# A four-layer graph network on one core: where VectorE's two-input operations in the sort, the first neighbour sum and the attention read from

**Trace summary.** The page is one execution under the profiler, slowest core; times in us unless marked ns, Lnnn a source line. Parts: engine busy times, 40 slices in busy tenths (PEclk is TensorE's granted clock), DMA queues, the critical chain, the costliest instruction groups (busy, mean ns, idle before and its releaser), DMA issues. The chain is left out here.

```text
span 9534.4 us, 121953 instructions
## 1 busy us (share of the span) xinstructions
PE 4706.1 (49%) x20884; PEld 3548.1 (37%) x20885; DVE 3963.1 (42%) x12018; ACT 1818.2 (19%) x5072; POOL 6589.0 (69%) x6566
## 2 busy tenths in 40 slices
PE   0000046654655566785555553555555555255554
PEld 0000034443544445343444332444444444244443
DVE  7782045454311113335666665222222221555554
ACT  0000000000100001214555553000000000255552
POOL 2787777777577774677777772677767777277771
PEclk9999987777777777897777776777777777655555
DMA  1001044445333333233333342333343334233333
GB/s 49 2 3 35 2 133 149 151 150 133 113 104 105 104 104 82 101 134 103 101 100 102 99 99 62 103 105 105 105 93 105 105 105 99 70 78 79 77 80 69
DMA packets 432724, 880.93 MB, mean 92 GB/s; under 512 B 147558, under 2 KB 251492, under 8 KB 425444
## 3 DMA queue, kind: packets, MB, share of 16 engines
q0 software_dynamic: 276352, 607.67, 25.0%
q1 hardware_dynamic: 156004, 269.31, 8.3%
HBM read 767.69 MB, written 108.83 MB: 92 GB/s over the span
## 5 line engine op out<-in xcount | busy, mean ns | idle before, releaser
L540 POOL DMA_INDIRECT g_rows<-h,g_idx x1664 | 1638.5, 985 | 560.4 <-issue 506.2
L598 PE MATMUL g_part<-g_rows,g_hot 128*128 128x257 f32 (+1 forms) x3328 | 1225.1, 548 | 902.7 <-DMA g_rows<-h,g_idx 898.9
L598 PEld LDWEIGHTS g_part<-g_rows,g_hot 128*128 128x128 f32 x3328 | 933.8, 288 | 1162.0 <-issue 953.2
L1033 POOL DMA_INDIRECT k_x<-l_rows,l1a_idx x832 | 934.0, 1123 | 268.0 <-issue 251.0
L1033 POOL DMA_INDIRECT k_x<-l_rows,l3a_idx x832 | 837.8, 1007 | 371.5 <-issue 235.9
L211 POOL DMA_INDIRECT rec_dst<-so_rec_ring,so_addr_ring x781 | 825.1, 1056 | 385.8 <-issue 240.0
L540 POOL DMA_INDIRECT l2d_rows<-support,l2d_idx x832 | 788.5, 948 | 386.1 <-issue 252.5
L540 POOL DMA_INDIRECT l2r_rows<-support,l2r_idx x832 | 788.7, 948 | 279.5 <-issue 252.5
L1168 PE MATMUL l1a_part<-k_x,l1a_hot 128*128 128x264 f32 x1664 | 658.0, 520 | 548.9 <-DVEq L1361 352.9
L598 PE MATMUL l2r_part<-l2r_rows,l2r_hot 128*128 128x256 f32 x1664 | 605.8, 543 | 456.3 <-DMA l2r_rows<-support,l2r_idx 456.3
L598 PE MATMUL l2d_part<-l2d_rows,l2d_hot 128*128 128x256 f32 x1664 | 599.8, 539 | 462.4 <-DMA l2d_rows<-support,l2d_idx 462.4
(11 more groups left out here) (416 smaller groups left out, 7965.8 us busy)
## 6 DMA issues: line engine op xcount, KB each, us to landing
g_keyrow<-edge_keys SPq DMA_DIRECT2D x104, 512.0 KB, 3.9
l_rows<-l1p_out SPq DMA_DIRECT2D x49, 1056.0 KB
g_rows<-h,g_idx POOLq DMA_INDIRECT x1664, 2.8
l1a_local_row<-edge_locals SPq DMA_DIRECT2D x52, 512.0 KB
l3a_local_row<-edge_locals SPq DMA_DIRECT2D x52, 512.0 KB
k_x<-l_rows,l1a_idx POOLq DMA_INDIRECT x832
l2d_rows<-support,l2d_idx POOLq DMA_INDIRECT x832, 2.7
l2r_rows<-support,l2r_idx POOLq DMA_INDIRECT x832, 2.7
```

The source lines that it names most:

```text
L540: pool.indirect_dma_start(out=rows[:, j, u, 0:width], out_offset=None, in_=table, in_offset=bass.IndirectOffsetOnAxis(ap=idx[:, j, u:u + 1 ...
L598: nc.tensor.matmul(flat(part[:, bass.ds(buckets[u] % RUNS, 1), 0:cols]), hot[:, j, u, :], rows[:, j, u, 0:cols], start=False, stop=True, s ...
L1033: pool.indirect_dma_start(out=rows[:, slot * GA + u, :], out_offset=None, in_=table, in_offset=bass.IndirectOffsetOnAxis(ap=idx[:, j, u:u ...
```

**Starting point.**

| what | value |
| --- | --- |
| median of 3 runs | 9540.3 us |
| the profiled execution's own time | 9536.19 us |
| its span | 9534.4 us |
| GpSimd (POOL) busy | 6589.0 us, 69% of the span |
| VectorE (DVE) busy | 3963.1 us, 42% |
| TensorE (PE) busy | 4706.1 us, 49% |
| ScalarE (ACT) busy | 1818.2 us, 19% |
| the clear of `sums` (L1373) | 2 of 11.06 us |
| one scalar one-hot of 128 columns, g0 (L619) | 0.30 us, 832 in 177.3 us |

**Computes.**

```python
h = relu(layernorm(x)); x = x + L0(h)   # two SAGE convolutions: nbr_mean @ w_l.T + x @ w_r.T + b
h = relu(layernorm(x)); x = x + L1(h)   # relational attention, 8 relations, 8 heads of 32
h = relu(layernorm(x)); x = x + L2(h)   # sum of alpha[rel] * support over both directions
h = relu(layernorm(x)); x = x + L3(h)   # attention, 2 heads of 64, then a linear layer

# the attention (L1 and L3 alike in this)
scores = leaky_relu(el[src] + er[dst], 0.2)
w = exp(scores - segment_max(scores, dst)[dst])
out = segment_sum((w / segment_sum(w, dst)[dst])[..., None] * h[src], dst)
```

**Patch.** In the sort the running sum is written to PSUM and the masked copy reads it from there; the second order is numbered in two halves of 391 columns instead of one stretch of 782. In the first sum the one-hots of the ranks are made by eight compares with a scalar per partition instead of one compare of two inputs, and so are the one-hots of l3a (16 per group instead of 2 compares). In both attentions ScalarE writes the weights a second time, into free columns of a PSUM bank, and the weighing reads them there. The clear of `sums` moves from VectorE to a DMA ahead of the other loads on its queue.

```diff
--- before.py
+++ after.py
@@ -127,7 +127,6 @@
         pads = box.sb("pads", [P, T, 4], I32)
         onesw = box.sb("onesw", [P, CE], BF16)
         match = box.sb("match", [P, CE])
-        run = box.sb("run", [P, CE])
         pos = box.sb("pos", [P, CE])
         posi = box.sb("posi", [P, CE], I32)
         slot_t = box.sb("slot_t", [P, CE], I32)
@@ -151,8 +150,9 @@
         rec_ring = box.sb("rec_ring", [P, SG, 4], I32)
         addr_ring = box.sb("addr_ring", [P, SG], I32)
         ps_tot = box.ps("ps_tot", [P, 512])[:, 0:NB]
-        ps_low = box.ps("ps_low", [P, 512])[:, 0:NB]
-        ps_nT = box.ps("ps_nT", [P, 512])[0:NB, 0:1]
+        counts = box.ps("counts", [P, 512])
+        ps_low, ps_nT = counts[:, 0:NB], counts[0:NB, 2 * NB:2 * NB + 1]
+        run = box.ps("run", [P, 512])
         ps_ends = box.ps("ps_end", [P, 512])
         ps_end, ps_before = ps_ends[0:NB, 0:1], ps_ends[0:NB, 1:2]
         ps_bk = box.ps("ps_bk", [P, 512])[:, 0:T // 2]
@@ -317,11 +317,11 @@
                             begin = start[:, bass.ds(i * U + u, 1)]
                             nc.vector.tensor_scalar(match[:, a:b], bucket[:, a:b], c.iota[:, bass.ds(i * U + u, 1)], None, ALU.is_equal)
                             dve.drain()
-                            nc.vector.tensor_tensor_scan(run[:, a:b], onesw[:, a:b], match[:, a:b], begin, ALU.mult, ALU.add)
+                            nc.vector.tensor_tensor_scan(run[:, 0:b - a], onesw[:, a:b], match[:, a:b], begin, ALU.mult, ALU.add)
                             dve.drain()
-                            nc.vector.copy_predicated(pos[:, a:b], match[:, a:b].bitcast(I32), run[:, a:b])
+                            nc.vector.copy_predicated(pos[:, a:b], match[:, a:b].bitcast(I32), run[:, 0:b - a])
                             if b < CE:
-                                nc.vector.tensor_copy(begin, run[:, b - 1:b])
+                                nc.vector.tensor_copy(begin, run[:, b - a - 1:b - a])
                             dve.drain()
                     nc.vector.tensor_copy(posi[:, a:b], pos[:, a:b])
                     dve.drain()
@@ -388,7 +388,8 @@
                 tile_buckets(0, by_dst)
 
                 place(1, todo[:, 0:CE, :])
-                number(0, CE)
+                number(0, CE // 2)
+                number(CE // 2, CE)
                 row(todo[:, 0:EC, 4], P, 0, EC)
                 row(todo[0:EREST, EC:CE, 4], EREST, EC, CE)
                 dve.drain().then_inc(todo_ready, 1)
@@ -651,10 +652,9 @@
                                                        ALU.is_lt, ALU.add, accum_out=rank[:, h, u:u + 1])
                     last.then_inc(ranks_made, 1)
                     dve.drain()
-                    nc.vector.tensor_tensor(
-                        place[h][:, :, :], c.iota[:, :].rearrange("p (o n) -> p o n", o=1).broadcast_to([P, G, P]),
-                        rank[:, h, :].rearrange("p (u o) -> p u o", o=1).broadcast_to([P, G, P]),
-                        ALU.is_equal).then_inc(places_made, 1)
+                    for u in range(G):
+                        last = nc.vector.tensor_scalar(place[h][:, u, :], c.iota[:, :], rank[:, h, u:u + 1], None, ALU.is_equal)
+                    last.then_inc(places_made, 1)
 
                 def keep(k, h):
                     dve.wait_ge(permuted, k + 1)
@@ -973,12 +973,13 @@
         ps_turn = box.ps("ps_turn", [P, 512])
         ps_tile = box.ps("ps_tile", [P, 512])
         ps_top = box.ps("ps_top", [P, 512])
+        ps_weight = ps_top[:, 3 * P:3 * P + TH].rearrange("p (u h) -> p u h", h=H)
         part = box.ps("part", [P, BANKS + 1, 512])
         names = ("held", "ready", "staged", "hot_made", "hotb_made", "hotT_made", "near_spread", "scored", "turned", "scanned",
                  "turned_back", "split", "delivered", "topped", "top_spread", "lowered", "weighed", "fell", "shrunk",
-                 "follows_made", "messages", "summed", "eased", "seen", "emptied")
+                 "follows_made", "messages", "summed", "eased", "seen", "emptied", "cleared")
         (held, ready, staged, hot_made, hotb_made, hotT_made, near_spread, scored, turned, scanned, turned_back, split,
-         delivered, topped, top_spread, lowered, weighed, fell, shrunk, follows_made, messages, summed, eased, seen, emptied) = (
+         delivered, topped, top_spread, lowered, weighed, fell, shrunk, follows_made, messages, summed, eased, seen, emptied, cleared) = (
             box.sem(n) for n in names)
         landed = [box.sem(f"landed{h}") for h in range(ring)]
         row_in = box.sem("row_in")
@@ -1000,6 +1001,8 @@
                         sp.dma_start(todo[:, h, :, :], later[0][:, bass.ds(k * SHARE + later[2], SHARE), :]).then_inc(fed[h], 16)
 
                 sp.wait_ge(ready, 1)
+                sp.dma_start(sums[:, :, :], c.zeros[:, :].rearrange("p (o c) -> p o c", o=1)
+                             .broadcast_to([P, NB + 1, ACCW])).then_inc(cleared, 16)
                 for k in range(2):
                     bring_row(k)
                     bring(k, k)
@@ -1058,6 +1061,7 @@
 
                 def weigh(k, slot):
                     act.wait_ge(lowered, k + 2)
+                    nc.scalar.activation(ps_weight, below[:, :, :], ACT.Exp).then_inc(weighed, 1)
                     nc.scalar.activation(rows[:, slot * GA:slot * GA + GA, :].rearrange("p u (h c) -> p u h c", h=H)[:, :, :, D1],
                                          below[:, :, :], ACT.Exp).then_inc(weighed, 1)
 
@@ -1088,6 +1092,7 @@
                     copy_hot(k, k, k)
                 fade(0)
                 weigh(0, 0)
+                act.wait_ge(cleared, 16)
 
                 def step(g, j):
                     k = g * CYCLE + j
@@ -1237,7 +1242,10 @@
                                             ALU.arith_shift_right).then_inc(staged, 1)
 
                 def make_hot(k, h):
-                    for u0 in range(0, GA, G):
+                    for u in range(GA if R == 1 else 0):
+                        last = nc.vector.tensor_scalar(hot[h][:, u, :], c.iota[:, :], order.local[:, bass.ds(k * GA + u, 1)], None,
+                                                       ALU.is_equal)
+                    for u0 in range(0, GA if R > 1 else 0, G):
                         last = nc.vector.tensor_tensor(
                             hot[h][:, u0:u0 + G, :], c.iota[:, :].rearrange("p (o n) -> p o n", o=1).broadcast_to([P, G, P]),
                             order.local[:, bass.ds(k * GA + u0, G)].rearrange("p (u o) -> p u o", o=1).broadcast_to([P, G, P]),
@@ -1361,16 +1369,16 @@
                     dve.drain().then_inc(eased, 1)
 
                 def weigh_rows(k, slot):
-                    dve.wait_ge(weighed, k + 1)
+                    dve.wait_ge(weighed, k * 2 + 2)
                     for q in range(NQ):
                         u0 = slot * GA + q * Q
                         m = rows[:, u0:u0 + Q, :].rearrange("p u (h c) -> p u h c", h=H)
-                        nc.vector.tensor_tensor(m[:, :, :, 0:D1], m[:, :, :, 0:D1], m[:, :, :, D1:C].broadcast_to([P, Q, H, D1]),
+                        w = ps_weight[:, q * Q:q * Q + Q, :].rearrange("p u (h o) -> p u h o", o=1)
+                        nc.vector.tensor_tensor(m[:, :, :, 0:D1], m[:, :, :, 0:D1], w.broadcast_to([P, Q, H, D1]),
                                                 ALU.mult).then_inc(messages, 1)
 
                 for j in range(CYCLE):
                     stage_indices(j, j)
-                nc.vector.memset(sums[:, :, :], 0.0)
                 for k in range(2):
                     make_hotT(0, k)
                     make_hot(k, k)
```

**Outcome.** The edit saved 2.3% of the run time.

The changed kernel takes 9315.81 us (median of 4 runs, 9312.91 to 9318.33) against 9538.31 us of the kernel before on the same chip; the ratio is 0.9767, with a 95% interval of 0.975 to 0.9784. That is 222.5 us less. The profiled spans are 9534.4 us before and 9311.1 us after.

The account below looks back on a forecast made before the run. GpSimd was taken to bound every stage the change touches, held up by VectorE's long operations with both inputs in SBUF. Gains of 237 us less 15 us for the clear gave 9540 - 222 = 9318 us, range 9240 to 9420 us.

Parts of the forecast that it names:

- Layer 1's weighing: In l1a, weighing from PSUM should give back 208 x 0.47 = 98 us of GpSimd's time.
- The step behind the forecast: In l1a, 2.8 us lost per group, charged as 0.47 us to each of six long VectorE operations, four the weighing.
- The first sum's compare: In the first sum, replacing the wide compare should give back 832 x 60 ns = 50 us.
- The sort: In the sort's 782-column stretch, 59 us is lost; the halved scan should hold GpSimd much less, giving back 40 us.
- Layer 3's attention: In l3a, replacing the wide compares, charged about 0.47 us each, should give back 104 x 0.47 = 49 us.
- the 0.69 us weighing: In l3a, the weighing was taken to cost GpSimd nothing, the compares accounting for the whole loss of 0.94 us per group.
- The clear by DMA: In both attentions, a 45 us transfer ahead of the first loads; gathers fill the ring meanwhile, so 15 us lost in all.
- The way to slower: VectorE's length causes the hold-up, nothing is given back, the clear delays both attentions by 45 us: 9630 us; slower 0.04.

**Why the prediction was right, and where it was wrong.**

**The main cause.** GpSimd issues indirect DMAs back to back through every stage that the change touches. One that it starts while VectorE runs an operation with both inputs in SBUF lasts until about 0.8 us after that operation ends, instead of 0.95 us in all. The change takes one input away to PSUM, or makes the operations short, and GpSimd's own instructions shrink by 254.6 us of busy time with their number unchanged; the kernel gets 222.5 us shorter. The strongest evidence is the weighing in layer 1's attention. With only the weighings put back to SBUF, at the same 1.22 us per operation, the kernel took 9413.6 us instead of 9315.8: 72 gathers started well inside such a weighing (at least 0.1 us after its start and 0.2 us before its end), and each took 1.31 us or more. With one input in PSUM 151 did, and none took more than 0.98 us. With the weighing in SBUF but in operations of half the length, the kernel took 9337.6 us.

**The total.** 9318 us was forecast, and 9315.8 measured. That it came within 2 us is luck: the sort was forecast 27 us too small and layer 3's attention 30 us too large, the 15 us loss by the clear did not come, and the errors cancelled.

**Layer 1's weighing: 98 us forecast.** Right in size. The stage of layer 1's attention (l1a) got 91.3 us shorter, and 99.1 us longer again when only the weighing went back to SBUF. Why the second is 8 us more than the first stays open. The step behind the forecast was to charge 0.47 us to each of the six operations of 1.22 us in a group. The four weighings cost 0.50 us each (103.8 us over 208). The two compares, which the change leaves as they are, cost less: all that l1a's gathers still take above layer 2's in the changed kernel is 35 us, at most 0.34 us for each of the 104.

**The first sum's compare: 50 us forecast.** Right in kind and somewhat large. The stage got 41.5 us shorter; with the wide compares put back it was 35.3 us longer. What makes the other 6 us stays open.

**The sort: 40 us forecast.** The mechanism was right and the size too small: 66.8 us. The scan was taken to keep part of its hold-up at half the length. In fact the halves held up next to nothing. Every one of the 49 long scans had held a scatter that started inside it, for 1.55 to 2.34 us in all; of the 98 half scans, 1.04 us each, one did, because beside 93 of them the scatter had started just before the scan or with it. That they fall so was not foreseen. With the second order in one stretch again, and all else as changed, the sort took 63.6 us longer. With the running sum in SBUF again, but in halves, it took 12.0 us longer. So most of the gain in the sort came from the split, and not from the masked copy's input.

**Layer 3's attention: 49 us forecast for its compares, 18.6 measured for the stage.** This is the step that failed, in two ways.
- The 59 ns that a gather of layer 3's attention (l3a) took above layer 2's were all charged to its two wide compares. The wide compares put back alone cost the gathers 17.1 us, the weighing put back to SBUF 13.4 us, and the clear put back on VectorE 10.9 us: together 41.4, against the 40.0 us by which the change shortened them. (That they agree so closely is partly chance: where no edit touches them, these gathers differ by up to 5 us.) That the 0.69 us weighing costs nothing, as was assumed, did not hold either. The longest gather of each attention, 10.6 us beside the 11 us clear, was in the trace of before and was not looked at; a mean over 832 gathers hid it.
- The gathers' gain did not all reach the end. VectorE's waits in l3a, before and then after, tell why (engine, line, waited for: total us, times, longest us):

```profile
DVE l3a_score L1277 <- DMA k_x<-l_rows,l3a_idx: 229.3, 52, 12.8
...
DVE k_x L1368 <- ACT k_x L1061: 81.7, 34, 6.0
```

```profile
DVE k_x L1377 <- ACT k_x L1065: 214.6, 51, 6.0
...
DVE l3a_score L1285 <- DMA k_x<-l_rows,l3a_idx: 5.4, 6, 1.2
```

  Before, VectorE waited 229.3 us for gathered rows, so GpSimd set the pace. After, it waits 5.4 us for rows and 214.6 us for ScalarE's exponential, which stands behind ScalarE's emptying of the banks. The pace of l3a is now set by the loop of VectorE, TensorE and ScalarE: its last matmul comes 65.6 us after the last gather starts, where it came 44.4 us after. Two runs bear this out. With the wide compares back, the gathers took 17.1 us more and the stage ended where it had (1116.1 us against 1115.8). With the weighing back in SBUF and one exponential instead of two, the gathers took 13.4 us more and the stage was 5.4 us shorter (5.1 in the run with half-length operations in layer 1, where l3a is the same). VectorE then waits 195.4 us for the exponential instead of 214.6 us. So the second exponential seems to cost l3a more than PSUM gives it; it was not put back by itself.

**The clear by DMA: 15 us of loss forecast.** The sign was wrong. It was priced as a delay only (45 us of transfer ahead of the first loads), and that part is there: VectorE waits 32.1 us in each attention for its first rows of node numbers. But the clear on VectorE had held one gather for 10.6 us in each attention. With it back on VectorE, the l1a stage was 2.5 us and the l3a stage 5.5 us longer, so in sum the DMA clear is even or a gain of up to 8 us.

**The way to slower** was that the length of VectorE's work and not the place of its inputs counts, so that nothing is given back. It fell with the weighing: the same 240 us of VectorE time cost 103.8 us more of gather time from SBUF than from PSUM. Half of it is true in another sense: with both inputs in SBUF, the length of one operation bounds how long it can hold a gather.

**What to carry to other kernels.**

Where GpSimd issues indirect DMAs back to back, read the mean time of one of them stage by stage against the lowest in the trace: here 948 ns was the floor, and what stood above it was nearly all VectorE's doing. Then look for VectorE's operations with two inputs in SBUF, the longest first, and for long fills; give one input to PSUM, or split the operation, which for layer 1's weighing gave back all but 17 us of what PSUM did and cost no PSUM. A split is the less sure of the two: it shortens each wait, but how many of GpSimd's instructions are caught depends on where they start, and here most came to start together with VectorE's operations. Read the starts in a timeline before counting on it. And look at the longest instruction of a group beside its mean, and ask before counting a gain which engine waits for which once the bound has moved.

**What the runs showed of the hardware.**

- An indirect DMA that GpSimd starts while a VectorE operation with two SBUF inputs is running is held, and ends 0.75 to 0.87 us after the end of that operation, however late it met it. A long scan of before ran from 603.98 to 605.83 us, and the scatter that began at 604.27 us ended at 606.60; unhindered ones take 0.95 us. All 49 scatters that started well inside a 1.85 us scan (at least 0.1 us after its start and 0.2 us before its end) were held, and all 72 gathers that started so in the 1.22 us weighings in SBUF.
- One that starts before the operation, or together with it, takes its 0.95 us all the same: in the changed kernel 93 scatters started from 0.3 us before to 0.03 us after the start of a 1.04 us scan, and none took more than 0.98 us.
- Short operations follow the same rule. With the weighing in SBUF, 25 gathers of layer 1's attention and 45 of layer 3's started well inside a weighing of 0.69 us (512 elements), and every one took between 1.02 and 1.40 us. On average a short operation costs far less than its share, since it can hold a gather only for its own rest and most gathers did not start inside one: 0.03 us of gather time for each of 0.69 us in layer 1 and 0.06 in layer 3, against 0.50 us for each of 1.22 us in layer 1, and 1.25 us for a 1.85 us scan over its two halves (61.3 us over 49 scans). Why so many starts fall together with VectorE's was not tried.
- The Trainium skill ("SBUF — State Buffer", section "SBUF: two separate sides") calls the shared ports an exclusive lock: whichever of the two starts first has them for the whole instruction, and the other is blocked. The counts above agree with it as far as GpSimd's instructions go, beside long operations and short ones: 70 of 70 gathers were held that started well inside a 0.69 us weighing, and none of 93 scatters that started ahead of a scan or with it. Whether VectorE waits in the opposite case was not measured.
- A fill of 13200 floats per partition on VectorE, with no input at all, took 11.06 us and held one gather for 10.6 us.
